# Normalising a transposed copy of x instead of transposing normalised x on TensorE

## What was changed

The host hands in x a second time, as `xt`, with the columns of x as rows. Mean and factor of each token are still taken from x with tokens on partitions; they are stored to memory as 128 pairs and read back as one row of 256 values broadcast to all partitions. VectorE then subtracts and multiplies on the `xt` tile, and writes `xnT` itself. `tx` on TensorE and the two copies of `xt` on ScalarE are gone.

```diff
@@ a_sp
+        def xt_load(i):
+            if i >= 2:
+                e.wait_ge(xn_ready, i - 1)
+            b, t = i // NKT, i % NKT
+            e.dma_start(out=xtb[i % 2][:], in_=xt_h[b, :, 128 * t:128 * t + 128].rearrange("(c p) t -> p c t", p=128)
+                        ).then_inc(xt_in[i % 2], 16)
+        def st_store(i):
+            e.wait_ge(ln_done, i + 1)
+            e.dma_start(out=sc_st[i], in_=st2[i % 2][:]).then_inc(st_s, 16)
+        def sb_load(i):
+            if i >= 1:
+                e.wait_ge(xn_ready, i)
+            e.wait_ge(st_s, 16 * (i + 1))
+            e.dma_start(out=stb[:].rearrange("p t k -> p (t k)"),
+                        in_=sc_st[i:i + 1].rearrange("o t k -> o (t k)").broadcast_to([128, 256])
+                        ).then_inc(sb_in, 16)
         x_load(0)
+        xt_load(0)
         e.dma_start(out=wk_sb[:], ...).then_inc(wk_in, 16)
         e.dma_start(out=wq_sb[:], ...).then_inc(wq_in, 16)
+        st_store(0)
+        sb_load(0)
         x_load(1)
+        xt_load(1)
         e.dma_start(out=wv_sb[:], ...).then_inc(wv_in, 16)
...
                 e.dma_start(out=sc_v[i - 1, :, :], in_=vst[(i - 1) % 2][:]).then_inc(st_v[(i - 1) % 2], 16)
+            if i + 1 < NSUB:
+                st_store(i + 1)
             if i + 3 < NSUB:
                 x_load(i + 3)
+            if 1 <= i and i + 1 < NSUB:
+                xt_load(i + 1)
+            if i + 1 < NSUB:
+                sb_load(i + 1)
@@ a_pe
-            if i + 1 < NSUB:
-                tx(i + 1)
@@ a_dve, ln
+            e.tensor_copy(out=st2[i % 2][:, 0:1], in_=mv[:, 0:1])
             settle()
-            e.tensor_scalar(out=xn[i % 2][:], in0=xb[p][:], scalar1=mv[:, 0:1], scalar2=r[:, 0:1],
-                            op0=ALU.subtract, op1=ALU.mult).then_inc(xn_ready, 1)
+            e.tensor_copy(out=st2[i % 2][:, 1:2], in_=r[:, 0:1]).then_inc(ln_done, 1)
+        def x_norm(i):
+            p = i % 2
+            e.wait_ge(xt_in[p], 16 * (i // 2 + 1))
+            e.wait_ge(sb_in, 16 * (i + 1))
+            if i >= 2:
+                e.wait_ge(v_full, 2 * (i - 1))
+                e.wait_ge(xh_done, i - 1)
+            step(e.tensor_sub(out=xnT[p][:], in0=xtb[p][:],
+                              in1=stb[:, :, 0].unsqueeze(1).broadcast_to([128, NCH, 128])))
+            settle()
+            e.tensor_mul(out=xnT[p][:], in0=xnT[p][:],
+                         in1=stb[:, :, 1].unsqueeze(1).broadcast_to([128, NCH, 128])).then_inc(xn_ready, 1)
@@ a_dve, main
                 normalise(2 * i, kr[i % 2], 0, kn_ready)
+            if i + 1 < NSUB:
+                x_norm(i + 1)
@@ a_act
-                e.activation(out=xnT[p][:, 4 * g:4 * g + 4, :].rearrange("p c t -> p (c t)"), in_=PS(6 + g),
-                             func=AF.Identity).then_inc(xt_evac, 1)
```

More of the change, by code:

```diff
@@ L62, in build_program @@
     x_hbm = nc.dram_tensor("x", [S, T, D], F32, kind="ExternalInput").ap()
+    xt_h = nc.dram_tensor("xt", [S, D, T], F32, kind="ExternalInput").ap()
     wq_h = nc.dram_tensor("wq", [D, D], F32, kind="ExternalInput").ap()
@@ L77, in build_program @@
     sc_xl = nc.dram_tensor("sc_xl", [NSUB, 128, NCH * 128], F16).ap()
+    sc_st = nc.dram_tensor("sc_st", [NSUB, 128, 2], F32).ap()
     sc_gq = nc.dram_tensor("sc_gq", [NT, NH, TGT], F32).ap()
@@ L102, in build_program @@
         xb = [ta(f"xb{i}", [128, D]) for i in range(3)]
-        xn = [ta(f"xn{i}", [128, D]) for i in range(2)]
+        xtb = [ta(f"xtb{i}", [128, NCH, 128]) for i in range(2)]
         xnT = [ta(f"xnT{i}", [128, NCH, 128]) for i in range(2)]
@@ L118, in build_program @@
         mv = ta("mv", [128, 2])
+        st2 = [ta(f"st2_{i}", [128, 2]) for i in range(2)]
+        stb = ta("stb", [128, 128, 2])
         lnv = ta("lnv", [128, 2])
@@ L166, in build_program @@
     x_in = [sem(f"x_in{i}") for i in range(3)]
-    ln_var, ln_sd, xn_ready = sem("ln_var"), sem("ln_sd"), sem("xn_ready")
-    tx_full, xt_evac, xg_ready = sem("tx_full"), sem("xt_evac"), sem("xg_ready")
+    ln_var, ln_sd, ln_done = sem("ln_var"), sem("ln_sd"), sem("ln_done")
+    st_s, sb_in = sem("st_s"), sem("sb_in")
+    xt_in = [sem(f"xt_in{i}") for i in range(2)]
+    xn_ready, xg_ready = sem("xn_ready"), sem("xg_ready")
     xh_done, xl_done = sem("xh_done"), sem("xl_done")
@@ L259, in x_load @@
             if i >= 3:
-                e.wait_ge(xn_ready, i - 2)
+                e.wait_ge(ln_done, i - 2)
             b, t = i // NKT, i % NKT
             e.dma_start(out=xb[i % 3][:], in_=x_hbm[b, 128 * t:128 * t + 128, :]).then_inc(x_in[i % 3], 16)
+        def xt_load(i):
[14 more added lines that the diff above has]
+                        ).then_inc(sb_in, 16)
         x_load(0)
+        xt_load(0)
         e.dma_start(out=wk_sb[:], in_=wk_h[:, :].rearrange("(c p) d -> p c d", p=128)).then_inc(wk_in, 16)
         e.dma_start(out=wq_sb[:], in_=wq_h[:, :].rearrange("(c p) d -> p c d", p=128)).then_inc(wq_in, 16)
+        st_store(0)
+        sb_load(0)
         x_load(1)
+        xt_load(1)
         e.dma_start(out=wv_sb[:], in_=wv_h[:, :].rearrange("(c p) d -> p c d", p=128)).then_inc(wv_in, 16)
@@ L304, in a_pe @@
     def a_pe(e):
[L305 to L312, removed]
         def bias(acc):
@@ L335, in a_pe @@
         e.wait_ge(cn_in, 16)
-        tx(0)
         for i in range(NSUB + 1):
@@ L412, in ln @@
             step(e.reciprocal(out=r[:], in_=r[:]))
+            if i >= 2:
+                e.wait_ge(st_s, 16 * (i - 1))
+            e.tensor_copy(out=st2[i % 2][:, 0:1], in_=mv[:, 0:1])
             settle()
-            if i >= 2:
-                e.wait_ge(tx_full, 2 * (i - 1))
-            e.tensor_scalar(out=xn[i % 2][:], in0=xb[p][:], scalar1=mv[:, 0:1], scalar2=r[:, 0:1],
-                            op0=ALU.subtract, op1=ALU.mult).then_inc(xn_ready, 1)
+            e.tensor_copy(out=st2[i % 2][:, 1:2], in_=r[:, 0:1]).then_inc(ln_done, 1)
[3 more added lines that the diff above has]
+            e.wait_ge(sb_in, 16 * (i + 1))
+            if i >= 2:
+                e.wait_ge(v_full, 2 * (i - 1))
[5 more added lines that the diff above has]
+                         in1=stb[:, :, 1].unsqueeze(1).broadcast_to([128, NCH, 128])).then_inc(xn_ready, 1)
         def x_split(i):
             p = i % 2
-            e.wait_ge(xt_evac, 2 * (i + 1))
+            e.wait_ge(xn_ready, i + 1)
             if i >= 1:
@@ L486, in a_dve @@
         ln(0)
+        x_norm(0)
         x_split(0)
@@ L505, in a_dve @@
                 normalise(2 * i, kr[i % 2], 0, kn_ready)
+            if i + 1 < NSUB:
+                x_norm(i + 1)
+            if i < NSUB:
                 if i == 0:
@@ L543, in ln_sqrt, with x_high @@
             e.activation(out=rr[i % 2][:], in_=lnv[:], func=AF.Sqrt).then_inc(ln_sd, 1)
-        def xt(i):
+        def x_high(i):
             p = i % 2
[L547 to L552, removed]
-                e.activation(out=xnT[p][:, 4 * g:4 * g + 4, :].rearrange("p c t -> p (c t)"), in_=PS(6 + g),
-                             func=AF.Identity).then_inc(xt_evac, 1)
-            e.wait_ge(xt_evac, 2 * (i + 1))
+            e.wait_ge(xn_ready, i + 1)
             if i >= 2:
@@ L591, in a_act @@
         ln_sqrt(0)
-        xt(0)
+        x_high(0)
         for i in range(NSUB + 1):
@@ L631, in a_act @@
             if i + 1 < NSUB:
-                xt(i + 1)
+                x_high(i + 1)
     def b_sp(e):
@@ L996 @@
     }
-    in_maps = [dict(base, x=np.ascontiguousarray(x[S * i:S * (i + 1)]))
+    in_maps = [dict(base, x=np.ascontiguousarray(x[S * i:S * (i + 1)]),
+                    xt=np.ascontiguousarray(x[S * i:S * (i + 1)].transpose(0, 2, 1)))
                for i in range(n_cores)]
```

## The program it belongs to

```python
def _layernorm(x, axis=-1, eps=1e-5):
    m = jnp.mean(x, axis=axis, keepdims=True)
    v = jnp.var(x, axis=axis, keepdims=True)
    return (x - m) / jnp.sqrt(v + eps)
...
    xn = _layernorm(x, axis=-1)                      # x: 16 x 2048 x 1024
    s = _L0_attn_ref(xn, ...)                        # q, k from layernorm(xn)*gamma+beta, v from xn
    g = _silu(_L0_ffn_ref(xn, ...))                  # gated FFN, hidden 3072
    x = x + s * g
```

## Where the time went without the edit

| what | value |
|---|---|
| time, median of 3 runs | 5784.34 us (5783.8 to 5784.77) |
| the profiled execution's own time | 5763.32 us |
| its span (slowest core) | 5761.7 us |
| TensorE busy | 5711.8 us (99%) |
| VectorE busy | 1378.1 us (24%) |
| ScalarE busy | 1762.4 us (31%) |
| TensorE busy in 0–60 / 60–200 / 200–600 us | 36.13 / 132.18 / 400.00 us |
| VectorE busy in 0–60 / 60–200 / 200–600 us | 36.84 / 73.75 / 236.86 us |
| share of the DMA engines in 0–60 / 60–200 / 200–600 us | 0.95 / 1.03 / 0.28 |

### Its profile

How to read it: one execution, slowest core, us unless ns; L and a number is a source line. 1 busy time by engine, 2 the same in 40 slices (tenths; PEclk the granted TensorE clock), 3 DMA queues, 4 the chain that set the end, 5 groups by cost and what they waited for, 6 DMA issues and landing times.

```text
span 5761.7 us, 61401 instructions; the slowest of 8 cores (5727.4 to 5761.7 us)
## 1 busy us (share of the span) xinstructions
PE 5711.8 (99%) x22312; PEld 2420.4 (42%) x22312; DVE 1378.1 (24%) x2128; ACT 1762.4 (31%) x2099; POOL 86.9 (2%) x168
## 2 busy tenths in 40 slices
PE   7999999999999999999999999999999999999999
PEld 3444444444334433443443344334434443443344
DVE  5665556555002101200110021002101200210021
ACT  2333333333550063025203500540153035104500
POOL 0000000000000000000000000000000000000000
PEclk9999999999899999999999999999999999999999
DMA  9811111111642144233314432342234134214321
GB/s 196 131 59 66 55 59 60 65 55 48 170 115 84 50 110 114 63 96 102 100 49 110 112 90 62 107 114 70 77 102 111 49 111 114 86 52 111 81 79 55
DMA packets 479234, 510.42 MB, mean 89 GB/s; under 512 B 22944, under 2 KB 351264, under 8 KB 478368
## 3 DMA queue, kind: packets, MB, share of 16 engines
q1 hardware_dynamic: 467552, 454.06, 27.4%
q0 software_dynamic: 11392, 52.44, 4.8%
HBM read 441.13 MB, written 103.02 MB: 94 GB/s over the span
## 4 chain that ended last, share of the span: by engine, by line
PE 99%; DMA 0%; ACT 0%; another core or an unknown queue 0%; issue 0%; DVE 0%; SPq 0%; POOL 0%; ACTq 0%; DVEq 0%; POOLq 0%
PE ps L322 23%; PE ps L746 16%; PE ps L733 8%; PE ps L734 8%; PE ps L805 8%; PE ps L784 6%; PE ps L815 6%; PE ps L813 6%; PE ps L792 6%; PE ps L791 6%; PE ps L785 6%; PE ps L331 1%; PE ps L310 0%; DMA wk_sb<-wk 0%; PE ps L748 0%
## 5 line engine op out<-in xcount | busy, mean ns | idle before, releaser
L897 ACT ACTIVATE p<-ps,cn_sb 128x1024 f32<-128x1024 f32 x1024 | 1087.1, 1114 | 732.6 <-PE ps L748 367.2
L746 PE MATMUL ps<-p,vp 128*64 128x512 f32 x2048 | 946.5, 606 | 0.0
L748 PE MATMUL ps<-p,vp 128*64 128x512 f32 x2048 | 946.5, 606 | 0.0
L733 PE MATMUL ps<-q,kp 128*128 128x512 f16 x2048 | 787.2, 384 | 6.4 <-ACT p L897 6.4
L734 PE MATMUL ps<-q,kp 128*128 128x512 f16 x2048 | 785.0, 383 | 0.0
L784 PE MATMUL ps<-xh,wg 128*128 128x512 f16 x1536 | 582.2, 379 | 0.0
L785 PE MATMUL ps<-xl,wg 128*128 128x512 f16 x1536 | 582.1, 379 | 0.0
L791 PE MATMUL ps<-xh,wu 128*128 128x512 f16 x1536 | 582.1, 379 | 0.0
L792 PE MATMUL ps<-xl,wu 128*128 128x512 f16 x1536 | 582.1, 379 | 0.0
L813 PE MATMUL ps<-wd,hh 128*128 128x512 f16 x1536 | 582.1, 379 | 0.0
L815 PE MATMUL ps<-wd,hl 128*128 128x512 f16 x1536 | 582.1, 379 | 0.0
(11 more groups left out here) (88 smaller groups left out, 3990.4 us busy)
## 6 DMA issues: line engine op xcount, KB each, us to landing
kp<-sc_k SPq DMA_DIRECT2D x64, 1024.0 KB, 8.1
vp<-sc_v SPq DMA_DIRECT2D x64, 1024.0 KB, 8.1
wg<-sc_wg SPq DMA_DIRECT2D x192, 256.0 KB, 2.6
wu<-sc_wu SPq DMA_DIRECT2D x192, 256.0 KB, 3.0
wd<-sc_wd SPq DMA_DIRECT2D x192, 256.0 KB, 2.7
xb<-x SPq DMA_DIRECT2D x32, 512.0 KB, 4.2
sc_v<-vst SPq DMA_DIRECT2D x32, 512.0 KB, 2.9
sc_k<-kst SPq DMA_DIRECT2D x32, 512.0 KB, 2.6
```

Source lines behind the costliest of these rows:

```text
L733: e.matmul(PS(al + o), kp[p][:, kt, o, :], q1[p][:, :, o, :], start=True, stop=False)
L746: e.matmul(ps[0:64, 512 * acc:512 * acc + 512], vp[p][:, kt, 0:64], p_sb[(u % NW) % NP][:, 0:512], start=(kt == 0), stop=(kt == NKT - 1))
L748: e.matmul(ps[64:128, 512 * acc:512 * acc + 512], vp[p][:, kt, 64:128], p_sb[(u % NW) % NP][:, 512:1024], start=(kt == 0), stop=(kt == NKT ...
L897: e.activation(out=p_sb[w % NP][:], in_=ps[:, 512 * al:512 * al + 1024], func=AF.Sigmoid, scale=SIG_SCALE, bias=sigb).then_inc(p_done, 1)
```

## On the chip

Slower: a run takes 1.5% more time than it did.

The changed kernel takes 5865.66 us (median of 5 runs, 5860.39 to 5874.66) against 5784.34 us: the ratio is 1.0151, with a 95% interval of 1.013 to 1.0173. The profiled execution's slowest core is core 0, with a span of 5872.6 us. All of the difference arises in stage A: stage B starts at 1567.23 us there, 109.6 us later than the 1457.66 us on the slowest core of before, core 7, and then takes 4305.4 us against 4304.0 us. The medians differ by 81.3 us, the two profiled executions, which the traces show, by 110.9 us. Some executions of these kernels run for long at a lower granted clock on one die or both; the times given are of executions without that, and a trace is read on the cores that are named.

The account below looks back on a forecast made before the run. The prediction took TensorE to bound the changed stage. Its terms, −26 us for transposes, +8 for the start, +5 for the next tile's read-back and +6 under the copies, summed to −7 us: 5777 us, range 5762 to 5799.

Parts of the forecast that it names:

- The transposes give back 26 us: TensorE's stream in the changed stage: 0.87 us of transposes a tile go for 30 tiles, saving 26 us.
- The steady state hides the new passes: VectorE in steady state: its waits before q evacuations, about 4.8 us a tile, hide the new passes, not a late read-back.
- The start costs 8 us up to the first v projection: First tile: first projection near 43 us instead of 21.35, v near 76 us instead of 67.82, costing 8 us.
- The next tile's read-back costs 5 us: Second tile: its statistics' read-back falls into the weight copies on the software queue, costing 5 us more.
- Six us in all for about six tiles under the copies: Tiles during the weight copies: statistics' store and read queue behind large transfers, costing 6 us on about six tiles.
- strongest way to the slow side: Tiles under the weight copies: each read-back 6 us late, so six tiles lose 36 us instead of 6; about 5807 us.
- the likeliest case: Central forecast of 5777 us, with 6 us put on about six tiles under the weight copies.

## Review

### Why the prediction was wrong

The prediction was 5777 us, between 5762 and 5799; the kernel took 5865.66 us. The main cause is that each tile's mean and factor make two transfers in series through memory while the weight copies keep the 16 DMA engines busy: 1 KB out took a median of 14.3 us and its broadcast back 20.3 us, VectorE stood in order behind them, and TensorE stood idle for 78.8 us between 60 and 350 us, where before it waited 7.8 us.

- *The transposes give back 26 us.* Right: a tile takes 43.2 us in mid-stage instead of 44.07.
- *The steady state hides the new passes.* Right: from 600 to 1400 us TensorE is busy for 797.54 of 800 us. With the weight copies spread over 24 tiles and the statistics read back once, it waits 0.24 us from 350 to 1400 us.
- *The start costs 8 us up to the first v projection.* The way was right, the sizes short. The first k projection began at 50.45 us, not near 43: the store landed at 37.6 us, behind wk and wq, and the read took 8.7 us where 2 us had been put. v began at 83.94 us, not near 76, and 16 us later than before.
- *The next tile's read-back costs 5 us.* It cost 25.2 us before that tile's k projection: its store took 8.8 us and its read 23.4 us. With the copies spread the same wait was 7.9 us.
- *Six us in all for about six tiles under the copies.* This step failed worst. Three tiles lost 18.6, 18.7 and 16.3 us, 53.6 us in all. The prediction had named the mechanism as its strongest way to the slow side, with 36 us; the likeliest case took one landing time of 16.9 us from the trace and counted a small excess over the slack. The trip has two such landings in series, and it began only when the statistics of the tile were ready: from 128.1 to 167.9 us for one tile, with VectorE ready at 148.5 us.
- *Left out of the sum: the clock.* Between 60 and 350 us the granted clock was 0.98 before and 0.83 after on the slowest core, and 0.91 after instead of 1.00 up to 600 us.

The sum on that core, core 0 beside core 7 of before, up to the start of stage B: 38.6 us to the second tile's k projection (123.04 against 84.46 us), 53.6 us in the three waits, about 3 us in small ones, −26 us for 30 tiles' transposes; that is 69 of the 109.6 us measured, and the remaining 40 us fit the matmuls that ran at the lower clock. TensorE's busy time bears this out: up to stage B it was 1430.7 us against 1421.4 us before, though about 28 us of transposes were gone, so its other work took about 37 us longer, and it stood idle for 136.5 us against 36.3 us.

That it is the load on the engines and not the order of one queue was shown by putting the statistics into a second queue while the copies ran: store and read still took 18.4 and 16.9 us there, against 15.6 and 19.1 us on the same core in the one queue. That the copies make this load was shown by spreading them over 24 tiles: TensorE's waits between 60 and 350 us fell to 13.1 us. Two runs of that kernel took 5811 and 5815 us beside 5763 and 5767 us of before on the same chip; what was left were a later start, waits of 19.0 us between 350 and 1400 us on core 0, and a clock of 0.89 on the cores that set the time. Leaving out 31 of the 32 round trips under the copies left 26.1 us of waits between 60 and 350 us, 21.9 us of them for the column tile, whose load also came late. Spreading the copies and leaving out the round trips together left 4.2 us there and gave a ratio to before of 1.0025 (1.0007 to 1.0044). Spreading the copies and sending all statistics through the second queue gave 0.9988 (0.995 to 1.0026). Reading the column tile in 4 KB rows instead of 512 bytes took nothing off TensorE's waits: 73.2 us against 54.9 us on the same core.

What stays open is how far the lower clock follows from the waits. All eight cores had 0.76 to 0.83 in 60–350 us with the waits. With the copies spread and the round trips left out, six of eight had 0.99, but two had 0.90 with the waits gone there too. With the copies spread and the second queue, four cores had 0.86 to 0.88 although no wait of theirs in this stretch was over 9 us, and one core that waited 14.2 and 9.6 us had 0.95.

### What to carry to other kernels

A value that is sent through memory to change its layout costs two landings in series, and both must be taken from the stretch of the trace where they will happen, at the load that the DMA engines have there, not from a mean over the stage. Compare their sum with the time from when the value is ready to when the in-order consumer reaches the wait; a transfer of 1 KB is no cheap one when the engines are full: here it took 14.3 us beside 9.1 to 24.7 us for stores of 256 and 512 KB. Removing 0.87 us a tile from the bounding engine is worth that only if nothing new on its chain can be late, and a background stream that harmed nobody before is the first thing to check.

### What the runs showed of the hardware

A second queue did not shorten the round trip while the copies filled the engines: 18.4 us for the store and 16.9 us for the read, against 15.6 and 19.1 us on the same core in the one queue. The Trainium skill (DMA: Bandwidth & Descriptors, "Issuing engines are not separate DMA queues") says that DMAs of all issuers run on the same 16 engines and interleave; this trace agrees. With the copies spread, the same second queue brought the read from 13.5 to 4.3 us, with no longer 1 MB of loads ahead of it. So the choice of queue did count once the engines had room, although that section puts the gain of another issuer at the issue time alone. The order in the queue need not be the whole reason, for the loads gained too: with the copies spread, a column tile took 13.6 to 14.1 us over the cores in 600–1350 us with the read in its queue, 6.0 to 7.2 us with the read in the other, and 5.9 to 8.1 us with no read at all.

TensorE's granted clock held at 0.81 for 150 us after the last of the long waits, which ended at 300 us, with the engine busy throughout (windows of core 0 of the changed kernel):

```profile
310.00:460.00 150.00, 150.00 (x326) 0.81 0.36 66
480.00:600.00 120.00, 119.76 (x317) 1.00 0.41 72
```

That is neither of the two levels of 1.2 and 2.4 GHz, and sixteen matmuls of one projection took 8.40 us in it instead of 6.9 us. The Trainium skill (TensorE: Matmul & The Clock Gate, Part 1) names a third state at 13/16 of the clock, a peak-current limit that takes a whole die to it; the 0.81 of this trace agrees with that figure, but not with the whole die: cores 2 and 3 of the same die had 1.00 and 0.99 between 310 and 460 us of their spans. Which limit acted here is not shown.
